# Where ScalarE takes an even head's masked exponentials: before or behind the first-layer point of the slot

## The edit

In ScalarE's loop `exp1(h - 1)` of an odd slot `h` is issued ahead of `point(4 * h)` and no longer behind it. Nothing else is moved; the operations and their waits are the same.

```diff
                         for g in second:
                             av_leave(g, 0)
-                        point(4 * h)
                         if now is not None and h % 2:
                             exp1(h - 1)
+                        point(4 * h)
                         for j in n.makes(h):
                             if h % 2 == 0:
                                 qk_out(j)
```

## What the kernel has to compute

```python
# _L1_attn_ref, per head; TOPK = 64 of 256 keys
scores = scores + jnp.einsum('bhid,ijd->bhij', q, rel_k)
top_vals = jax.lax.top_k(scores, TOPK)[0]
threshold = top_vals[..., -1:]
scores = jnp.where(scores < threshold, -jnp.inf, scores)
attn = jax.nn.softmax(scores, axis=-1)
...
# _L0_attn_ref, for the next image: causal softmax, 16 heads of 16
att = jnp.where(causal[None, None], att, -jnp.inf)
att = jax.nn.softmax(att, axis=-1)
```

## The kernel as it stood

| what | value |
|---|---|
| median of 3 runs | 3697.45 us (3693.98 to 3706.24) |
| the profiled execution: time, span | 3692.49 us, 3690.4 us |
| VectorE (DVE) busy | 3327.5 us, 90% of the span |
| TensorE (PE) busy | 2871.5 us, 78% |
| GpSimd (POOL) busy | 1974.3 us, 53% |
| ScalarE (ACT) busy | 1886.3 us, 51% |

### Profiler output for the unedited kernel

The page is one execution under the profiler, slowest core; times in us unless marked ns, Lnnn a source line. Parts: engine busy times, 40 slices in busy tenths (PEclk is TensorE's granted clock), DMA queues, the critical chain, the costliest instruction groups (busy, mean ns, idle before and its releaser), DMA issues. The chain is left out here.

```text
span 3690.4 us, 65967 instructions
## 1 busy us (share of the span) xinstructions
PE 2871.5 (78%) x18104; PEld 1909.1 (52%) x18104; DVE 3327.5 (90%) x14013; ACT 1886.3 (51%) x6025; POOL 1974.3 (53%) x3174
## 2 busy tenths in 40 slices
PE   2668878888888888788887888887878878865575
PEld 2445555555555555555555555555555555543223
DVE  6689999999999999999999999999999999999122
ACT  1246565656555555655565656555565656543100
POOL 1336565666665565656566565656565655655100
PEclk9588989888989998898889899998999898987667
DMA  6022322232322232232323232232323232334499
GB/s 205 38 89 78 101 87 86 90 97 81 98 86 84 89 95 86 87 101 81 95 82 97 84 95 85 89 100 81 95 87 92 84 94 80 97 125 129 139 389 318
DMA packets 362023, 396.18 MB, mean 107 GB/s; under 512 B 88851, under 2 KB 350518, under 8 KB 359734
## 3 DMA queue, kind: packets, MB, share of 16 engines
q1 hardware_dynamic: 357046, 387.78, 33.1%
q10 hardware_dynamic: 4608, 4.20, 0.3%
HBM read 202.62 MB, written 189.27 MB: 106 GB/s over the span
## 5 line engine op out<-in xcount | busy, mean ns | idle before, releaser
L1757 DVE MAX8 top<-shared 128x8 f32<-128x256 f32 x3456 | 1287.1, 413 | 0.0
L1765 DVE MATCH_REPLACE8 shared<-top,shared 128x256 f32<-128x256 f32 x3072 | 1233.5, 409 | 0.0
L1392 ACT ACTIVATE shared<-bank 128x512 f32<-128x512 f32 (+2 forms) x800 | 382.9, 487 | 459.5 <-PE bank L1302 160.6
L1320 PE MATMUL bank<-shared 128*64 128x256 f32 x3072 | 481.4, 440 | 56.5 <-ACT shared L1392 48.2
L966 POOL TENSOR_TENSOR scores<-scores,rel_in 128x512 f32<-128x512 f32 x256 | 325.7, 1273 | 330.3 <-ACT scores L1392 320.8
L974 POOL TENSOR_SCALAR shared<-scores,top 128x256 f32<-128x256 f32 x256 | 293.4, 1146 | 259.0 <-DVE top L1755 245.2
L992 POOL TENSOR_SCALAR shared<-shared,rsum 128x256 f32<-128x256 f32 x512 | 250.7, 502 | 249.7 <-DVE rsum L1779 222.3
L1320 PEld LDWEIGHTS bank<-shared 128*64 128x64 f32 x3072 | 211.8, 152 | 248.6 <-issue 136.2
L984 POOL TENSOR_SCALAR spare<-spare,rsum 128x128 f32<-128x128 f32 (+1 forms) x512 | 226.9, 462 | 209.4 <-DVE rsum L1659 209.3
L1278 PE MATMUL bank<-xnT,wqk 128*128 128x256 f32 x1024 | 298.7, 444 | 26.1 <-ACT xnT L1392 26.1
L1533 ACT ACTIVATE shared<-scores,nmax 128x256 f32<-128x256 f32 x512 | 242.7, 502 | 71.5 <-POOL nmax L946 65.0
(11 more groups left out here) (213 smaller groups left out, 6605.0 us busy)
## 6 DMA issues: line engine op xcount, KB each, us to landing
rel_scr<-rel_sb SPq DMA_DIRECT2D x256, 383.0 KB, 2.5
rel_in<-rel_scr SPq DMA_DIRECT2D x256, 256.0 KB, 3.0
att_scr<-shared SPq DMA_DIRECT2D x256, 256.0 KB, 2.1
shared<-att_scr SPq DMA_DIRECT2D x256, 127.0 KB, 2.2
spare<-in_w SPq DMA_DIRECT2D x18, 1024.0 KB, 13.8
w<-in_w SPq DMA_DIRECT2D x18, 1024.0 KB, 12.6
fc<-in_w SPq DMA_DIRECT2D x14, 1024.0 KB, 13.6
wqk<-in_w SPq DMA_DIRECT2D x7, 1024.0 KB, 14.1
```

Of the source, the lines that this page charges most:

```text
L1320: ins = pe.matmul(outs[i], v, probsT1[:, i, kc, :], start=(kc == 0), stop=(k > 0 and kc == NT - 1))
L1392: act.activation(dst, src, ACT.Copy, **kw).then_inc(done, 1)
L1757: last[t] = ch.step(dve.max(top[:, h % 2, t, r, :], src))
L1765: last[t] = ch.step(dve.match_replace(work[:, t, :], top[:, h % 2, t, r, :], src, NEG))
```

## Timing with the edit

Slower: a run takes 0.98% more time than it did.

| | median us | ratio to before (95% interval) |
|---|---|---|
| before (6 runs) | 3696.69 | |
| after (6 runs) | 3732.72 | 1.0098 (1.0081 to 1.0115) |

The kernel became slower by 3732.72 - 3696.69 = 36.0 us, about 1%. The profiled execution after has a span of 3735.9 us, 45.5 us more than before.

What follows compares the result with a forecast made beforehand. The prediction took VectorE to set the time where the change acts. Winning 15 x 1.24 = 18.6 us, with the delayed point inside slack, gave 3697 - 18 = 3679 us; predicted 3680 us, 8 times in 10 within 3671 to 3696 us.

Steps and rivals of the forecast that it cites:

- VectorE sets the time, and its largest wait in the middle is for the even head's exponentials in slot 7: Mid-program, VectorE is 90% busy; its one large wait, the reciprocal held by ScalarE's exponentials, is 29.8 us in 15 waits.
- Put first, those exponentials end 1.24 us earlier, and all of that is won: Slot 7: exponentials and reciprocal come 1.24 us earlier, fully on VectorE's path; about 0.75 us of each wait stays.
- This term of the sum, 18.6 us: Gain from the shorter VectorE wait in slot 7: 15 turns x 1.24 us = 18.6 us.
- What pays is the point in slot 11, within slack: Slot 11: ScalarE waits for negated maxima, MLP input emptied near 1565.0 not 1561.2 us, later work about 1 us late, inside slack.
- Slots without work at the point are untouched: Slots where ScalarE has no work at the point were claimed to stay untouched.
- The rival, "a new wait of 2 to 4 us in each turn": Delayed point holds TensorE in slots 1, 5, 11 or 15; 2.5 us waits give 3716 us; slower by over 0.3%: 0.06.

## Review

### Why the prediction was wrong

The prediction was 3680 us, within 3671 to 3696 us and most likely faster. The kernel took 3732.72 us. The main cause is slot 5: there ScalarE reaches the even head's exponentials before GpSimd has masked the scores, and with them first in its queue it stands idle for 4.7 us (in 10 of 14 turns, 3.4 us in the others) with the point's ready work behind it. VectorE then waits 3.6 us in each turn for ScalarE's gate exponential, which is part of the delayed work. With the new order in slot 5 alone the kernel took 3725.78 us; with the new order everywhere but in slot 5 it took 3693.35 us, as before (3695.67 us in the same set of runs). With the whole change, but VectorE's gate step one point later, it took 3700.05 us.

Step by step:

- **VectorE sets the time, and its largest wait in the middle is for the even head's exponentials in slot 7.** Right: 29.8 us in 15 waits. (VectorE shows 9 tenths or more from the fourth slice of the page before on; the third shows 8.)
- **Put first, those exponentials end 1.24 us earlier, and all of that is won.** The exponentials did come earlier, but nothing was won. With the new order in slot 7 alone the wait shrank from 2.07 to 1.16 us in each turn, but VectorE then waited 0.80 us in the same slot for the first layer's exponentials, which come from the same full ScalarE queue. The slot kept its 16.54 us, and the kernel took 3691.88 us in place of 3678 us, 3.8 us less than before in the same set. This term of the sum, 18.6 us, was mis-sized: nothing of it shows in the slot. The trace before showed the limit: that later result was only 0.4 us ahead of VectorE. The Trainium skill says in TensorE: Matmul & The Clock Gate, section "Architectural detail: the array is 16× 32×32, not 1× 128×128", that ScalarE's queue is strictly first in, first out. The traces agree: ready copies and exponentials stood behind the one that waited, for 4.69 us.
- **What pays is the point in slot 11, within slack.** The kind of cost was named, ScalarE waiting for the negated maxima ahead of ready work, but it was looked at in slot 11 and not in slot 5. For slot 11 it held: the slot took 12.05 us before and after. The step that failed, and that turned the sign, is that the cost of the delayed point was put at nothing in every slot: in slot 5 it was 4.26 us a turn. In one turn of the trace before, GpSimd's maxima came there at 1485.83 us, while ScalarE was at the point already from 1482.60 us on, and the gate exponential behind it had 1.4 us to spare. Over 14 turns the point came 5.5 us later (6.79 us into the slot and not 1.27 us) and the gate exponential 5.4 us later, against a mean slack of 1.8 us: that leaves the wait of 3.6 us.
- **Slots without work at the point are untouched.** Right. Slots 3, 9 and 13 stayed within 0.13 us.
- **The rival, "a new wait of 2 to 4 us in each turn" in slots 1, 5, 11 or 15, from a point that comes late and holds TensorE.** The wait came, in slot 5 and at 3.6 us. The time named for it was 3716 us, and slower by over 0.3% was given 6 chances in 100. Its account differs in three things: VectorE waited for ScalarE's own late queue, with TensorE as a part of the lateness only; VectorE's own work took longer, as below; and slot 7 won 2.0 us, not 1.24 us, since the delay in slot 5 let TensorE and ScalarE catch up (with slot 5 alone in the new order slot 7 took 14.50 us and not 16.54 us).

TensorE idled for 7.30 us in slot 5 (in 10 of 14 turns, 5.4 us in the others) and ran at 1.2 GHz, not 2.4 GHz, for the next matmuls (granted clock 0.50): 2.08 us for eight score matmuls that took 1.13 us in 8 of the 14 turns before and 2.08 us in the other 6, where ScalarE's exponentials covered them. The Trainium skill, in the same page under "What's actually happening", describes a clock that is at half rate by default and is released by activity; the trace agrees with its 0.50 behind the idle stretch.

In each turn the change costs 4.26 us in slot 5, of which 3.6 us are the wait and 0.56 us are longer masking operations of VectorE, wins 2.02 us in slot 7, and costs 0.47 us in slot 15 and 0.2 us elsewhere: 2.9 us, and with 15 turns that have a next image 43 us, near the 45.5 us between the two profiled spans and more than the 36.0 us between the medians. The cost of slot 15 wasn't run by itself. By the rows it is 0.26 us more of VectorE's wait for SyncE at the start of the next turn (10.8 us in 15 waits before, 14.7 us after) and 0.2 us of longer masking operations. With the order changed in all slots but slot 5 that slot took 13.20 us, with slot 7 alone 12.92 us; the difference is too small to be seen in the times.

### What to carry to other kernels

Before an operation is moved forward in an engine's queue, look in every slot that runs the same code, not in the one that shows the wait: where its input is ready the move takes from the work behind it no more than the operation's own time, and where it isn't, everything behind waits too. A wait that is shortened is worth no more than the slack of the next wait for the same queue; list, for the engine that sets the time, each later result of that queue and how far ahead of its use it comes. If the order must differ between slots, it can be written so, but check first that the queue isn't full there: in slot 7, with its queue full, the exchange only moved the wait. And look at more than one turn: the turn shown here for slot 5 was the one in which ScalarE came latest to the point.

### What the runs showed of the hardware

VectorE's masking operation and a GpSimd TENSOR_TENSOR took longer where they ran at the same time. In slot 5 of the kernel after, VectorE and GpSimd:

```profile
1514.78 0.46 DVE L1786 SCALAR_TENSOR_TENSOR shared<-scores,top,shared 128x256 f32<-128x256 f32 x1
1514.94 0.99 POOL L915 TENSOR_TENSOR shared<-shared 32x256 f32<-32x256 f32 x1 [1.94 <-DVE shared L1688]
...
1515.19 1.03 DVE L1786 SCALAR_TENSOR_TENSOR shared<-scores,top,shared 128x256 f32<-128x256 f32 x1
```

The same GpSimd operation of the kernel before:

```profile
1494.87 0.72 POOL L915 TENSOR_TENSOR shared<-shared 32x256 f32<-32x256 f32 x1
```

The second operation took 1.03 us and not 0.46 us, and GpSimd's took 0.99 us (0.99 to 1.00 us in all 14 turns) and not the 0.72 us of the kernel before, where it ran beside the search and not beside L1786. The wait for the gate exponential had brought the two together; over the slot, the two L1786 operations together went from a mean of 0.93 to 1.49 us. The Trainium skill, page SBUF — State Buffer, section "🔬 SBUF: two separate sides", says that a VectorE operation with two SBUF inputs and a GpSimd operation that reads SBUF exclude each other for the whole instruction. The extra 0.57 us and 0.27 us agree with one waiting for the other in turn.
